# Dummy matmuls around the first one-hot products and among the score vectors, and three edge tiles moved behind a transpose stage

**Trace summary.** One profiled execution on the slowest core, in us unless ns is written; L12 is line 12 of the kernel. 1 busy time (PEld: TensorE's weight loads), 2 busy tenths in 40 slices (PEclk: granted clock), 3 DMA queues, 4 the chain that ended last, 5 costly groups with the idle time before them and its releaser, 6 DMA issues.

```text
span 109.2 us, 1847 instructions
## 1 busy us (share of the span) xinstructions
PE 97.2 (89%) x658; PEld 78.1 (72%) x659; DVE 80.8 (74%) x200; ACT 62.6 (57%) x137; POOL 47.6 (44%) x44
## 2 busy tenths in 40 slices
PE   5789997999925999999799989999999995969990
PEld 2266673663625998667599978899999982859890
DVE  3899989899593076299999878963879698894241
ACT  3868439495784025689999804777991421572200
POOL 6009994000009999673009500049999990000000
PEclk9999999999985558999999999999999999999999
DMA  3589999980000000000000000000000000000014
GB/s 99 178 316 417 375 376 381 388 308 24 3 0 0 0 0 6 0 0 0 0 0 0 6 0 0 0 0 0 6 0 6 0 0 0 6 0 0 0 53 140
DMA packets 5001, 8.43 MB, mean 77 GB/s; under 512 B 1152, under 2 KB 1408, under 8 KB 4992
## 3 DMA queue, kind: packets, MB, share of 16 engines
q1 hardware_dynamic: 4704, 7.79, 19.9%
q10 hardware_dynamic: 288, 0.52, 1.3%
HBM read 7.79 MB, written 0.52 MB: 76 GB/s over the span
## 4 chain that ended last, share of the span: by engine, by line
PE 44%; DVE 25%; ACT 15%; POOL 7%; issue 4%; DMA 2%; DVEq 0%; ACTq 0%; POOLq 0%
PE bank L869 9%; POOL ew_hi L275 7%; PE bank L945 6%; PE bank L1116 5%; ACT src_lo L375 5%; DVE src_hot L557 4%; PE bank L1052 4%; PE bank L979 3%; ACT w_l L450 3%; PE bank L901 3%; PE bank L880 3%; DVE l_normed L796 2%; ACT w_l L458 2%; PE bank L890 2%; DVE dst_hot L551 2%
## 5 line engine op out<-in xcount | busy, mean ns | idle before, releaser
L869 PE MATMUL bank<-src_hot,dst_hot 128*128 128x256 f16 x68 | 16.4, 282 | 3.1 <-DVE src_hot L557 3.1
L869 PE MATMUL bank<-src_lo,dst_hot 128*128 128x256 f16 x68 | 16.3, 281 | 0.0
L375 ACT ACTIVATE src_lo<-src_hot,ew_lo 128x256 f16<-128x256 f16 x22 | 10.2, 567 | 1.7 <-POOL ew_scale L281 1.7
L306 POOL TENSOR_TENSOR dst_hot<-dst_hot,ew_scale 128x512 bf16<-128x512 bf16 x6 | 7.1, 1182 | 9.2 <-DVE h L531 8.8
L869 PEld LDWEIGHTS bank<-src_hot,dst_hot 128*128 128x128 bf16 x68 | 6.9, 102 | 4.4 <-issue 3.2
L300 POOL TENSOR_TENSOR wl_low<-w_l2l,wl_high 128x512 fp32r<-128x512 f32 x4 | 5.2, 1296 | 10.6 <-DVE h_low L545 10.0
L275 POOL CAST ew_hi<-ew_man 128x34 f16<-128x34 f32 x1 | 7.2, 7157 | 5.9 <-DVE ew_exp L590 5.9
L852 PEld LDWEIGHTS bank<-dst_hot,src_hot 128*128 128x128 f16 x68 | 6.4, 97 | 4.1 <-DVE src_hot L551 2.6
L852 PE MATMUL bank<-dst_hot,src_hot 128*128 128x256 bf16 x68 | 8.7, 277 | 0.6 <-DVE src_hot L551 0.5
L1052 PE MATMUL bank<-wx,probs 128*128 128x65 f32 x64 | 8.0, 271 | 0.4 <-DVE probs L714 0.4
L1052 PEld LDWEIGHTS bank<-wx,probs 128*128 128x128 f32 x64 | 7.7, 192 | 0.6 <-DVE probs L714 0.6
(11 more groups left out here) (207 smaller groups left out, 269.1 us busy)
## 6 DMA issues: line engine op xcount, KB each, us to landing
w_l<-in_w SPq DMA_DIRECT2D x1, 1024.0 KB, 8.2
w_l<-in_ws SPq DMA_DIRECT2D x1, 1024.0 KB, 10.4
probs<-in_ws_T SPq DMA_DIRECT2D x1, 1024.0 KB, 11.8
w_l2l<-in_wl_T SPq DMA_DIRECT2D x1, 1024.0 KB, 12.8
w_l<-in_w_T SPq DMA_DIRECT2D x1, 1024.0 KB, 14.4
w_l<-in_wr_T SPq DMA_DIRECT2D x1, 1024.0 KB, 8.4
rows_s<-in_rows SPq DMA_DIRECT2D x1, 794.0 KB, 11.9
x<-in_x ACTq DMA_DIRECT2D x2, 256.0 KB, 3.1
```

Source lines behind the costliest of these rows:

```text
L306: last = nc.gpsimd.tensor_tensor(out[:, g], hot[:, g], factor[:, 2 * g:2 * g + 2].unsqueeze(1).broadcast_to([P, N, 2]), ALU.mult)
L375: last = nc.scalar.activation(src_lo[:, g, :, i], src_hot[:, g, :, i], ACT.Copy, scale=ew_lo32[:, 2 * g + i:2 * g + i + 1])
L869: last = nc.tensor.matmul(halves(2)[:, half, :], dst_hot[:, e // 2, half * P:(half + 1) * P, e % 2], part[:, e // 2, :, e % 2], start=(e + ...
```

**Starting point.**

- median of 2 runs: 111.79 us (111.62 to 111.96)
- the profiled execution, its own time: 110.93 us
- its span: 109.2 us
- PE (TensorE matmul) busy: 97.2 us, 89% of the span
- DVE (VectorE) busy: 80.8 us, 74%
- ACT (ScalarE) busy: 62.6 us, 57%
- POOL (GpSimd) busy: 47.6 us, 44%
- mean granted TensorE clock, share of 2.4 GHz: 0.953
- six dummies at the start: 1.19 to 3.93 us
- first one-hot products, first transposes: start at 4.15 and 5.21 us
- POOL CAST ew_hi, L275, on the chain that ended last: 8.35 to 15.52 us

**Reference program.**

```python
# layer 0: diffusion over the 0/1 adjacency matrix
h = x @ W + b
adj = adj / jnp.maximum(adj.sum(axis=1, keepdims=True), 1.0)
out = diffusion_weights[0] * h
cur = h
for i in range(STEPS):                      # 3
    cur = adj @ cur
    out = out + diffusion_weights[i + 1] * cur
return relu(out)
# layer 1, per head
Wx = x @ Ws[h] + Wb[h]
s = Wx[v_tgt] @ a_w[h, :d] + Wx[v_src] @ a_w[h, d:] + a_b[h]
alpha = segment_softmax(leaky_relu(s, 0.2), v_tgt)
out = segment_sum(alpha[:, None] * Wx[v_src], v_tgt)
# layer 2: mean of the neighbours, two projections, relu, batch norm
# layer 3
agg = segment_sum(x[src] * edge_weight[:, None], dst)
out = agg @ W.T
```

**Change tried.** Eight dummies instead of six stand ahead of the first one-hot products, two more ahead of the first transposes, and one behind them. Among the score vectors, three dummies follow the second quarter and three the last. Edge tile 0 goes from the middle of the score vectors to the place of tiles 1 and 2, behind the transposes of layer 1.

```diff
-            keep_warm(7, 6)
+            keep_warm(7, 8)
             count_edges(0)
+            keep_warm(7, 2)
             pe.wait_ge(S["eye_ok"], 1)
             transpose_h(0, "h0T_pe", (0,))
+            keep_warm(7, 1)
             count_edges(1)
             transpose_h(0, "h0T_pe", (1,))
             count_edges(2)
...
             for k in range(KT):
                 score_vectors(k, k + 1)
-                if k == 1:
-                    weigh_edges(0, 1)
+                if k % 2:
+                    keep_warm(7, 3)
 
 
             transpose_h(1, "h1T_pe")
             pe.wait_ge(S["rdeg_ok"], 1)
             row_of(bank[1], lambda t: rdeg[:, t:t + 1]).then_inc(S["rdegb_pe"], 1)
-            weigh_edges(1, 3)
+            weigh_edges(0, 3)
             pe.wait_ge(S["v_hi"], 2)
```

**Forecast.** TensorE was taken to bound the stretch from 28.9 to 44 us, at half speed. Transposes ending 5.5 us earlier and 0.2 more gave 5.7 us, less about 0.7, for a forecast of 106.8 us, range 105.7 to 109.2.

**Outcome.** The kernel now needs 4.8% less time.

| | before | after |
|---|---|---|
| median of the series measured together | 111.52 us (10 executions, 110.16 to 112.12) | 105.56 us (11 executions, 105.39 to 105.81) |
| the profiled execution, its own time | 110.93 us | 105.59 us |
| its span | 109.2 us | 103.8 us |
| mean granted TensorE clock | 0.953 | 1.0 |
| PE busy | 97.2 us, 89% | 96.2 us, 93% |

The ratio of the times is 0.9519, with a 95% interval of 0.9487 to 0.955: 4.8% faster. It compares only the executions within 1.5% of the fastest of their kernel, which before are six of the ten (110.16 to 111.62 us, mean 110.91 us) and after all eleven, so it is not the quotient of the medians, 0.947.

The account below looks back on a forecast made before the run.

Parts of the forecast that it names:

- both causes: TensorE, 28.9 to 44 us: edge tile 0 waits 3.06 us for VectorE's scaling of src_hot, and the matmuls after it run at half speed.
- its start times for the full change: On TensorE after the change: transposes start near 34.3 us, score product near 37.1 us instead of 42.75.
- two groups of three at 0.65 us each: Dummies of 512 columns among the score vectors: about 0.21 us each at the full clock, 0.65 us per three.
- The prediction's rival: At the score vectors: 48-column matmuls load PE too lightly, the clock falls anyway, early dummies leak through; about 112.3 us.
- nearly all of them absorbed behind GpSimd's ew_hi: Early dummies delay the first one-hot products about 0.5 us; GpSimd's ew_hi until 15.5 us and 0.6 us PE idling absorb nearly all.
- The step that was mis-sized: At the attention scores: about 0.7 us of the 5.7 us gain lost, as GpSimd's wr_low and dst_hot work now runs alongside.

**Why the prediction was right, and what it sized wrongly.**

**The main cause.** One edge tile stood in TensorE's program order between two score vectors, ahead of work that was ready, and waited 3.06 us for VectorE's scaling of src_hot. During that wait the granted clock fell from 2.4 to 1.2 GHz and was full again only at 42 us, so that the 8 us of matmuls from 33.85 us on ran at half speed. With that tile put behind the transposes and nothing else changed, the kernel took 104.47 us, against 111.42 before it in the same series, and 105.56 with the full change. The move is the whole gain, and more.

**The split between wait and clock.** With the tile left in place and 14 dummies filling the wait, the kernel took 107.84 us and the matmuls behind the wait kept their full speed. In the traces, the stretch from the first score matmul to the score product (the matmuls that turn the score vectors into attention scores) is 13.60 us before, 9.83 with the wait filled, and 6.68 with the tile moved alone. So 3.77 us are the half clock, and 3.15 us the wait itself. The prediction had both causes, and its start times for the full change held: transposes at 34.3 us (measured 34.26), the score product near 37.1 (37.10 in the chain of waits, 36.85 in the timeline).

**The dummies among the score vectors.** The prediction entered them as time that PE spends for nothing, two groups of three at 0.65 us each, and they are that: taking all six out shortened the stretch from 7.86 to 6.68 us, and the kernel by 1.1 us (105.6 to 104.47, in one series, both without the early dummies). The prediction's rival was that matmuls of 48 columns load TensorE too lightly, so that the clock falls although it never stops. Without any added dummy the profiled executions show 1.00 throughout the stretch, with 32 score matmuls in 3.67 us, and the rival fails as an account of the usual time. For the rest it is open: in two of ten executions of the move alone the mean granted clock was 0.981 and the time 107.78 and 108.05 us. By mean and span that is some 4 us at 1.2 GHz (an estimate), against 10 us in the trace before, and where it lay isn't recorded. Six executions with the early dummies and the move but no middle ones had none of these.

**The early dummies.** The prediction had nearly all of them absorbed behind GpSimd's ew_hi, and alone they leave the median as it is: 111.45 us against 111.42. In the traces they delayed the score vectors by 0.09 us in the full change, by 0.30 when added alone, and by 0.33 beside the move. What the prediction did not foresee is that the times with and without them differ in spread. In one trace without them, that with the wait filled, PE reached full speed late: the first 12 one-hot products after the transposes took 2.77 us instead of 1.5, and every later stage came some 1.4 us late. Of 14 executions that have the move but not the early dummies (ten of the move alone, four with the middle dummies), five took 0.9 to 3.8 us more than the lowest of their kernel. Of 17 with both the move and the early dummies none lay over 0.56 us above it. That the early dummies prevent a late start is the likely reason and not shown, since no trace of those five was kept.

The Trainium skill, "TensorE: Matmul & The Clock Gate", Part 1, says that the point at which the clock rises differs from run to run, by about 0.5 us. The two traces agree that it differs, but by more than that: with the wait filled, four transposes still took 1.06 us at 8.90 us, while the same four took 0.60 at 7.27 us before. The measurement decides here.

**The step that was mis-sized.** The prediction took 0.7 us off the 5.7 us by which the score product comes sooner, mostly for GpSimd's work on wr_low and dst_hot running beside the attention scores. The rows of the chains of waits, before and after, for the score product and for edge tiles 6 to 17, which stand behind the attention heads:

```profile
42.75 1.41 PE bank L1001 x12
...
65.97 5.44 PE bank L869 x48
```

```profile
37.10 1.41 PE bank L1003 x12
...
60.61 5.44 PE bank L869 x48
```

So 5.65 us at the score product became 5.36 us behind the attention heads, and stayed 5.3 to 5.4 us to the end: 0.3 lost, not 0.7. The loss lies in one small step of VectorE, the largest score of each group of heads. Its first and third, before and after:

```profile
47.75 0.17 DVE L705 SCALAR_TENSOR_TENSOR top<-zmax,tu 128x4 f32<-128x4 f32 x1
...
53.01 0.17 DVE L705 SCALAR_TENSOR_TENSOR top<-zmax,tu 128x4 f32<-128x4 f32 x1
```

```profile
42.10 0.35 DVE L705 SCALAR_TENSOR_TENSOR top<-zmax,tu 128x4 f32<-128x4 f32 x1
...
47.54 0.52 DVE L705 SCALAR_TENSOR_TENSOR top<-zmax,tu 128x4 f32<-128x4 f32 x1
```

The lead of the kernel after falls from 5.65 to 5.47 us at the first. Behind the third it is 5.36 us, as VectorE before waited 0.16 us for PE there and so lost a part too. The larger steps kept their length (0.42 us for L698 in both). GpSimd's work did overlap, 37.06 to 45.80 us against attention scores from 40.43. But at the first of these steps GpSimd was busy in both traces, and at the third only after. That the overlap costs the 0.3 us is therefore not shown.

**The forecast of 106.8 us** stands 1.2 us above the median of 105.56, which lies just under the low end of the forecast's range, 105.7. A part of 0.4 us is the saving: 5.0 us forecast, against 5.35 us between the mean of the six lower executions before, 110.91 us, and the median after, which is also what the two traces differ by. The other 0.9 us is the base: the forecast started from 111.79 us, not 110.91, because the kernel before has no single time. The measured ratio applied to 111.79 us gives 106.4. The executions of the kernel before run from 110.16 to 113.24 us over all series, and the four under 111 us in the series of the experiments have a mean granted clock of 0.969 instead of 0.953, which is 7 us at half clock instead of 10 (an estimate from mean and span). So the fall lasts longer or shorter from one execution to the next. The change removes that variation together with the fall. That the median gains 6.0 us and not 5.35, because the four executions of ten near 112 us are gone too, was not foreseen.

**What to carry to other kernels.**

Where an in-order engine waits in the middle of work that is ready, try to put the instruction that waits behind that work before padding the wait. Here the move gave 7 us and padding the same wait 3.6. Price a stall of TensorE by the whole stretch until the granted clock is back, not by the idle time: 3.06 us idle cost 6.9 us. Judge dummies by the spread of many executions as well as by the median: with the early ones the spread was narrower, at a cost of up to 0.3 us in the traces, the middle ones cost about 1 us, and with the early ones in place six executions without them showed nothing that they prevent.

**What the runs showed of the hardware that was not expected.**

The clock fell early in the wait and came back late. Before, PE was idle from 30.78 us, the window from 31 to 32 us already has 0.87, and that from 42 us is the first with 1.00. In the kernel with the early dummies alone it was idle from 31.08 us, and the windows from 32 and from 42 us have 0.73 and 0.65. So in both it was about 10 us at 1.2 GHz for 3.06 us of waiting.

At the start of the kernel the row of the granted clock is no guide. It reads 1.00 from the first microsecond, yet the six dummies of 512 columns take 2.74 us (about 0.43 us each) while the fourteen in the filled wait take 3.19 us (about 0.21 each). Twice the spacing is what the half clock does elsewhere in the trace before: products of 256 columns follow each other every 0.21 us at a granted 0.50 and every 0.11 us at 1.00. The Trainium skill, "TensorE: Matmul & The Clock Gate", Part 1, "Seeing it yourself", warns that recorded clock events can't be fully trusted. The trace agrees, and the spacing of equal matmuls is the better reading there.
